# A transformer block of two FP4 feed-forwards around attention on one core: another order of attention's steps, other score banks, and a woven start of attention

## The edit

Tables and helpers. `TOGETHER` lists feed-forward steps (f.) and attention steps (a.) in one row; `together` runs one iteration of each phase woven by it. A 2 in FFN_TO_ATT stands for that: the feed-forward's loop ends at 13, and its iterations 13 to 16 are woven with attention's 0 to 3.

```diff
@@ ATT_LAG = {step: lag ...
     "lnS lnA lnE",
-    "lnN xT bias stack qk split",
-    "v",
-    "S0 S1 S2 S3 S4 S5 S6 S7",
-    "S8 S9 S10 S11 nmS nm ST0",
-    "ST1 ST2 ST3 ST4 ST5 AV0 ST6 ST7 AV1 ST8 ST9 ST10 ST11 AV2",
-    "AV3 oT0 oT1 yT",
-    "wo",
+    "lnN bias xT xTc qk c1 split c2",
+    "third stack v",
+    "",
+    "S0 S1 S2 S3 S4 S5 S6 S7 S8 S9 S10 S11",
+    "nmS nm ST0 ST1 ST2 ST3 ST4",
+    "ST5 ST6 ST7 ST8 ST9 ST10 ST11 AV0 AV1 AV2 AV3 oc0 oc1",
+    "oT0 oT1 n0 n1 yT yTc wo wa",
@@ ATT_ORDER
-ST1 ST2 S8 lnN AV3 S9 v S10 ST3 xT wo S11 nmS ST4 ST5 AV0 ST6 oT0 ST7 bias nm stack S0 qk AV1
-split S1 S2 ST8 ST9 lnS S3 oT1 ST10 lnA S4 lnE ST11 S5 yT ST0 S6 AV2 S7
+nmS ST5 S0 AV0 oT0 third  ST6 lnN n0 S1  ST7 nm S2 stack  ST8 S3 AV1 bias
...
-FFN_TO_ATT = [0, 1, 0, 0, 1, 0, 1, 0, 1, 1, 1, 1, 1]
-ATT_TO_FFN = [0, 0, 0, 1, 0, 1, 0, 1, 0, 1, 0, 1]
+XT_TURNS = 2
+NM_TURNS = ATT_UNROLL - 1
+FFN1_END = 13
+FFN_TO_ATT = [2, 2, 2, 2, 0, 1, 0, 1, 0, 1, 1]
+TOGETHER = """
+f.xT a.lnN f.lnS f.hq a.xT f.lnA f.lnE f.xq f.gu0 a.xTc f.xr f.hr a.third a.stack f.h0 a.qk f.hT0 a.c1 f.gu1
+a.lnS f.lnN f.hT1 a.split f.dn f.h1 a.lnA a.lnE a.bias a.c2 a.v
+""".split()
+ATT_TO_FFN = [0, 1, 0, 1, 0, 0, 0, 1, 0, 1, 0, 1]
-ATT_BANK = {"xT": "at0", "qk": "at0", "v": "at1", "nm": "at1", "oT0": "at0", "oT1": "at1", "yT": "at1", "wo": "at1"}
-ATT_BANK.update({f"S{c}": f"s{c % 2}" for c in range(CHUNKS)})
+ATT_BANK = {"oT0": "at0", "oT1": "at0", "yT": "at0", "wo": "at0", "nm": "at1", "xT": "at1", "qk": "at1", "v": "at1"}
+ATT_BANK.update({f"S{c}": f"s{c % 3}" for c in range(CHUNKS)})
-ATT_BANK.update({f"AV{g}": f"ot{g % 2}" for g in range(GROUPS)})
+AV_BANK = "ot0"
...
+def together(ffn, att, ffn_it, att_it):
+    for name in TOGETHER:
+        if name[0] == "f":
+            ffn.step(name[2:], ffn_it, ffn_it)
+        else:
+            att.step(name[2:], att_it, att_it)
...
-        ffn1_ps = FfnBanks(gate=(st0, s0), up=(at1, s1), xT=at0, hT=(ot0, ot1), dn=st1)
-        ffn2_ps = FfnBanks(gate=(s1, st1), up=(st0, ot0), xT=s0, hT=(ot1, at0), dn=at1)
+        ffn1_ps = FfnBanks(gate=(s0, s2), up=(s1, st0), xT=st1, hT=at0, dn=ot0)
+        ffn2_ps = FfnBanks(gate=(s0, at1), up=(s1, s2), xT=at1, hT=st0, dn=st1)
```

The steps' own code. Attention's steps are cut finer (xTc, c1, c2, third, oc, n, yTc, wa are the copies, casts and additions that were inside xT, qk, split, AV, oT, yT and wo), so that each engine's part has its own place. Heads share strips, and the weights of q and k are copied in a head order that fits:

```diff
-            nc.gpsimd.tensor_copy(wqk[:, :, :, :].rearrange("c n d h -> c n h d"),
-                                  wqkvo[:, 0:2, :].rearrange("c n (h d) -> c n h d", d=D)).then_inc(wqk_ready, 1)
+            for n in range(2):
+                for half in range(2):
+                    nc.gpsimd.tensor_copy(
+                        wqk[:, n].rearrange("c d (g p i) -> c g p i d", p=2, i=HG)[:, :, half],
...
-                    nc.scalar.copy(oT[:, s % OT_TURNS, g, :], ps[:, 0:T]).then_inc(done, 1)
+                    nc.scalar.copy(oT[:, s % OT_TURNS, pair, :], att_ps[AV_BANK][:, 0:T]).then_inc(taken["AV"], 1)
...
-                        dve.wait_ge(nm_step, 4 * b)
+                        dve.wait_ge(nm_step, 4 * (b - 1) + 2)
...
@@ x_transpose (second feed-forward)
+                        pe.wait_ge(silu_ready[1], n)
...
@@ h_transpose
-                        if base or not first(b, 1):
-                            pe.wait_ge(hT_read[j], 2 * n)
+                        if j:
+                            pe.wait_ge(hT_read[0], 2 * (n + 1))
+                        elif base or not first(b, 1):
+                            pe.wait_ge(hT_read[1], 2 * n)
...
@@ attend: heads of two groups meet in one strip, the second adds to the first
+                def window(s, j, i):
+                    head = 2 * HG * pair + 2 * i + half
+                    at = VW * head + (0 if half else SLOT)
+                    return v_stack[:, s, j, at:at + VW]
...
-                        nc.tensor.matmul(ps[VW * h:VW * h + VW, 0:T], v_stack[:, s, 0, HG * g + h, :],
-                                         probs[:, slot + h // 2, T * (h % 2):T * (h % 2) + T], start=True, stop=False,
+                        nc.tensor.matmul(ps[VW * h:VW * h + VW, 0:T], window(s, 0, h),
+                                         probs[:, slot + h // 2, T * (h % 2):T * (h % 2) + T], start=(half == 0), stop=False,
...
@@ o_transpose
-                    for g in range(GROUPS):
+                    for g in range(PAIRS):
```

More of the change, by code:

```diff
@@ L136, with __init__ @@
 class Pipeline:
-    def __init__(self, order, lag, unroll, batches, steps):
+    def __init__(self, order, lag, unroll, batches, steps, end=None):
         self.order, self.lag, self.unroll, self.batches, self.steps = order, lag, unroll, batches, steps
@@ L145, in __init__, with step @@
         self.start = depth + 1
-        self.end = self.start + (batches - self.start) // unroll * unroll
+        self.end = end or self.start + (batches - self.start) // unroll * unroll
         self.stop = batches + depth
+    def step(self, name, it, turn):
+        b = it - self.lag[name]
+        if name in self.steps and not (isinstance(it, int) and not 0 <= b < self.batches):
+            self.steps[name](b, (turn - self.lag[name]) % self.unroll, it)
     def iteration(self, it, turn):
         for name in self.order:
-            b = it - self.lag[name]
-            if name in self.steps and not (isinstance(it, int) and not 0 <= b < self.batches):
-                self.steps[name](b, (turn - self.lag[name]) % self.unroll, it)
+            self.step(name, it, turn)
     def peeled(self, its):
@@ L174, in all_phases @@
     ffn2.peeled(range(ffn2.end, ffn2.stop))
+def together(ffn, att, ffn_it, att_it):
+    assert all(att_it < att.lag[name] for name in att.order if f"a.{name}" not in TOGETHER)
+    for name in TOGETHER:
[3 more added lines that the diff above has]
+            att.step(name[2:], att_it, att_it)
 def hand_over(a, b, mix):
@@ L541, in a_x_copy @@
                 ps, done = wait_filled("xT", b)
-                if not first(b, 1):
-                    act.wait_ge(filled["v"], b)
-                nc.scalar.copy(a_xT[:, :], ps[:, 0:T]).then_inc(done, 1)
+                if not first(b, XT_TURNS):
+                    act.wait_ge(filled["v"], b - XT_TURNS + 1)
+                nc.scalar.copy(a_xT[:, s % XT_TURNS, :], ps[:, 0:T]).then_inc(done, 1)
             def first_parts(b, s, it):
@@ L855, in transpose_down @@
                     rows = P if t < KT - 1 else KLAST
-                    last = nc.tensor.transpose(banks[3][0:rows, C * t:C * t + C], wd[:, t, 0:rows], ident[:, :])
+                    last = nc.tensor.transpose(banks[7][0:rows, C * t:C * t + C], wd[:, t, 0:rows], ident[:, :])
                 last.then_inc(wT_filled, 1)
@@ L862, in x_transpose @@
                     n = b + base
-                    if base and first(b, 1):
-                        pe.wait_ge(taken["S"], CHUNKS * NB)
+                    if base:
+                        if first(b, 1):
+                            pe.wait_ge(taken["nm"], NB)
+                        pe.wait_ge(silu_ready[1], n)
                     pe.wait_ge(xquant.ready, n + 1)
@@ L906, in down @@
                     if base and first(b, 1):
[L907 removed]
+                        pe.wait_ge(taken["ST"], CHUNKS * NB)
                     for j in range(NT):
@@ L1006, in attend @@
             def attend(g):
-                def f(b, s, it):
-                    ps, done = bank_for(f"AV{g}", b, it)
+                pair, half = g // 2, g % 2
+                def window(s, j, i):
+                    head = 2 * HG * pair + 2 * i + half
+                    at = VW * head + (0 if half else SLOT)
+                    return v_stack[:, s, j, at:at + VW]
+                def f(b, s, it):
+                    ps = att_ps[AV_BANK]
+                    if half == 0:
+                        if g == 0 and first(b, 1):
+                            pe.wait_ge(x_ready, NB)
+                        else:
+                            pe.wait_ge(taken["AV"], PAIRS * b + pair)
                     if g == 0:
```

100 lines of the change are left out of this document (54 added, 46 removed).

## The program it belongs to

```python
x = x + 0.5 * ffn(layernorm(x), w_gate, w_up, w_down)
x = x + attn(layernorm(x), Wq, Wk, Wv, Wo, bo)     # A = QK^T / sqrt(8), masked, softmax, A V, Wo, + bo
x = x + 0.5 * ffn(layernorm(x), w_gate, w_up, w_down)
# ffn: h = silu(fp4(x) @ fp4(w_gate).T) * (fp4(x) @ fp4(w_up).T);  fp4(h) @ fp4(w_down).T
# fp4: blocks of 16, scale = max|x| / 6, values rounded to 0, .5, 1, 1.5, 2, 3, 4, 6 times scale
```

## Where the time went without the edit

| | us |
|---|---|
| median of three timed runs (lowest, highest) | 548.26 (543.59, 550.89) |
| the profiled execution's own time | 552.34 |
| its span, first to last instruction | 550.5 |
| busy: PE, DVE, ACT, POOL | 451.1, 431.7, 311.5, 247.5 |

### Profiler output for the unedited kernel

How to read it: one execution, slowest core, us unless ns; L and a number is a source line. 1 busy time by engine, 2 the same in 40 slices (tenths; PEclk the granted TensorE clock), 3 DMA queues, 4 the chain that set the end, 5 groups by cost and what they waited for, 6 DMA issues and landing times.

```text
span 550.5 us, 13010 instructions
## 1 busy us (share of the span) xinstructions
PE 451.1 (82%) x3689; PEld 318.3 (58%) x3689; DVE 431.7 (78%) x1221; ACT 311.5 (57%) x746; POOL 247.5 (45%) x447
## 2 busy tenths in 40 slices
PE   0767787787467899999999999999888578878785
PEld 0445565565354566666776667676545355555564
DVE  6799999998426668777777778878747999999982
ACT  2245544554342567777777777776575455445542
POOL 3244434452322356655555565554463444344421
PEclk9979989899696689999999999999989999898997
DMA  7500000000245524344334444441000000000001
GB/s 214 166 0 3 0 0 0 0 0 1 65 117 161 151 83 121 98 129 128 108 109 126 126 124 123 108 113 40 3 4 2 1 20 20 19 19 10 19 19 30
DMA packets 30525, 35.50 MB, mean 64 GB/s; under 512 B 1683, under 2 KB 27283, under 8 KB 28179
## 3 DMA queue, kind: packets, MB, share of 16 engines
q1 hardware_dynamic: 30483, 34.99, 22.8%
HBM read 21.91 MB, written 10.49 MB: 59 GB/s over the span
## 4 chain that ended last, share of the span: by engine, by line
PE 37%; issue 25%; DVE 23%; POOL 6%; ACT 5%; DMA 2%; DVEq 1%; POOLq 1%; ACTq 0%
PE bank L973 6%; PE bank L1015 5%; PE bank L970 5%; DVE nm L796 5%; PE bank L1001 5%; POOL hq_out L419 4%; PE bank L950 3%; PE bank L912 2%; PE bank L1019 2%; DVE hq_normed L646 2%; DMA q_stack<-nmT 2%; DVE hq_amax L635 2%; PE bank L882 2%; PE bank L883 1%; PE bank L957 1%
## 5 line engine op out<-in xcount | busy, mean ns | idle before, releaser
L796 DVE TENSOR_REDUCE nm<-bank 128x2 f32<-128x512 f32 (+1 forms) x192 | 128.6, 686 | 39.9 <-PE bank L973 37.1
L454 POOL TENSOR_SCALAR_AFFINE_SELECT probs<-probs 128x256 f32<-128x256 f32 (+1 forms) x192 | 91.5, 486 | 69.2 <-ACT probs L578 65.5
L578 ACT ACTIVATE probs<-bank 128x512 f32<-128x512 f32 x192 | 108.6, 596 | 22.9 <-PE bank L1001 21.4
L912 PE MATMUL bank<-wdT,f_hT 128*128 128x128 f32 (+1 forms) x384 | 61.1, 298 | 35.9 <-ACT f_hT L523 35.5
L912 PEld LDWEIGHTS bank<-wdT,f_hT 128*128 128x128 f32 (+1 forms) x384 | 50.4, 200 | 46.0 <-ACT f_hT L523 26.5
L973 PE MATMUL bank<-k_stack,q_stack 72*128 72x256 bf16 (+1 forms) x512 | 76.6, 253 | 0.0
L882 PE MATMUL bank<-wguT,f_xT 128*128 128x352 f32 x128 | 57.6, 535 | 20.7 <-ACT f_xT L505 20.7
L1001 PE MATMUL bank<-q_stack,k_stack 75*128 75x256 bf16 (+1 forms) x512 | 68.4, 252 | 5.0 <-ACT probs L578 3.3
L970 PE MATMUL bank<-causal,ident_bf 128*128 128x256 bf16 (+1 forms) x192 | 62.4, 325 | 4.6 <-DVE nm L796 4.3
L484 ACT ACTIVATE hq_magic<-hq_exps 128x704 bf16<-128x704 bf16 x32 | 25.3, 790 | 65.2 <-DVE hq_exps L655 65.2
L408 POOL TENSOR_TENSOR fln_mean_neg<-fln_mv,minus_one 128x2 f32<-128x2 f32 x32 | 6.3, 197 | 118.1 <-DVE fln_var_eps L685 118.1
(11 more groups left out here) (122 smaller groups left out, 924.0 us busy)
## 6 DMA issues: line engine op xcount, KB each, us to landing
q_stack<-q_parts SPq DMA_DIRECT2D x16, 576.0 KB
k_stack<-k_parts SPq DMA_DIRECT2D x16, 576.0 KB
q_parts<-qk_parts SPq DMA_DIRECT2D x16, 192.0 KB, 2.1
k_parts<-qk_parts SPq DMA_DIRECT2D x16, 192.0 KB, 2.4
v_stack<-zeros_bf SPq DMA_DIRECT2D x1, 2048.0 KB, 10.0
k_parts<-qk_parts SPq DMA_DIRECT2D x16, 128.0 KB, 2.3
out_dram<-x_all SPq DMA_DIRECT2D x16, 128.0 KB, 1.8
q_stack<-nmT SPq DMA_DIRECT2D x16, 24.0 KB
```

The lines of the kernel that those rows point to most:

```text
L454: nc.gpsimd.affine_select(out=v, in_=v, compare_op=ALU.is_ge, fill=0.0, base=0, pattern=[[0, heads], [1, P]], channel_multiplier=-1).then_ ...
L578: nc.scalar.activation(probs[:, c, :], ps[:, :], ACT.Exp, scale=SCALE).then_inc(done, 1)
L796: nc.vector.tensor_reduce(nm[:, j, h0:h0 + n], ps[:, :].rearrange("p (h k) -> p h k", h=n), AX_X, ALU.max, negate=True).then_inc(done, 1)
L912: last = nc.tensor.matmul(ps.dn[:, C * j:C * j + C], f_hT[0:k, t, P * j:P * j + P], wdT[0:k, t, :], start=(t == 0), stop=False)
```

## Measured

New time over old: 0.9659, so faster.

The changed kernel takes 529.0 us (median of 4 runs, 528.82 to 529.12) against 548.58 for the four runs of the kernel before beside it (543.59 to 550.89): a ratio of 0.9659, 95% interval 0.9601 to 0.9717. Forecast were 524.0 us and a range of 508 to 540. The profiled execution has a span of 527.3 us, where the sum had 526.5. That close a total hides two large errors of opposite sign.

| piece | before | predicted | after | after minus predicted |
|---|---|---|---|---|
| head, to feed-forward 13 | 99.0 | 99.0 | 97.4 | -1.6 |
| fill, to the first looped attention iteration | 132.5 | 110.6 | 104.3 | -6.3 |
| loop, 8 iterations | 119.8 | 111.2 | 109.7 | -1.5 |
| drain, to feed-forward 5 of the second | 87.0 | 93.6 | 106.0 | +12.4 |
| tail | 112.1 | 112.1 | 109.9 | -2.2 |

What follows compares the result with a forecast made beforehand. VectorE was taken to bound the feed-forward and TensorE the attention loop, with neither busy between. Pieces of 99.0 + 110.6 + 111.2 + 93.6 + 112.1 gave a 526.5 us span, 24.0 less, so 524 from the median; range 508 to 540.

Steps and rivals of the forecast that it cites:

- The loop: Eight looped attention iterations: 13.9 us a batch instead of 14.98, 111.2 us instead of 119.8, a gain of 8.6.
- The strips' 0.44 us: Attention loop: heads sharing accumulator strips halve the transposes of each oT step, saving TensorE 0.44 us a batch.
- The two waits of 0.31 us: Attention loop: TensorE's waits before split-maxima transposes and a score chunk both vanish, saving 0.62 us a batch.
- The woven iterations: Fill, feed-forward 13 to 16 with attention steps inside: ScalarE sets 9.8 us each, 37.4 us for the four.
- The fill, the rest: Feed-forward 17 to attention 7: brings the fill to 105.6 us, plus 5 for low clock, 110.6 against 132.5.
- my first rival: TensorE stays near 1.2 GHz through attention 6 and 7, adding 13 us: 537 us; chance 0.14.
- My rival of the weave in series: Fill: the four woven iterations take as long as both kinds in series, losing 12 of 22 us: 536; chance 0.06.
- The drain: Loop's end to feed-forward 5 of the second: more work left there, 93.6 us against 87.0, a loss of 6.6.
- 51.4 + 4.5: Drain: 51.4 us of TensorE work in attention 16 to 19, plus 4.5 for the two feed-forward pieces between.
- Head and tail: Up to feed-forward 13, and from feed-forward 5 of the second: carried over unchanged at 99.0 and 112.1 us.
- ScalarE as the bound: Woven iterations take 12.2 us instead of 9.8 and the loop keeps 14.5 a batch: 536 us; chance 0.09.
- One bank for two groups: hT copies lie open in 32 feed-forward iterations (20.2 us), oT copies in 16 batches (11.8): 556 us; chance 0.04.

Runs made afterwards that it cites:

- the run with two: The changed kernel with the score chunks on two banks instead of three, all else kept: 536.05 us, ratio 0.9802 to the kernel before.
- The serial fill: The changed kernel with only the weave undone, attention's first iterations standing whole between the feed-forward's last ones: 544.74 us, ratio 0.9961 to the kernel before.
- the kernel with the woven drain: The changed kernel with feed-forward 1 to 3 of the second woven step by step into attention 20 to 22: 524.24 us, ratio 0.9581 to the kernel before.
- the changed kernel's other trace: Trace from the changed kernel run once more, unaltered, beside later kernels on one chip: 530.29 us, ratio 0.9706 to the kernel before.
- the run on the kernel before: The kernel before with one edit, both hT halves of the feed-forward sharing one bank: 545.81 us beside 547.88, ratio 0.9978.
- the run with the old mix: The changed kernel with the last attention and first second-feed-forward iterations mixed as in the kernel before: 529.28 us, ratio 0.9657 to the kernel before.

## Looking back

### Why the prediction was right, and where it was not

- **Time and range: right,** and partly by luck: the fill came out 6 us shorter than forecast, the drain 12 longer.
- **The loop: right.** 13.71 us against 13.9. The strips' 0.44 us was measured by doubling them. The two waits of 0.31 us are gone; of their 0.62 us a batch the third bank is worth 0.25 by the run with two; the rest, and 0.2 us that I did not foresee, I put down to the new spacing, which no run took apart.
- **The woven iterations: mechanism right, length too small.** 40.2 us against 37.4; the 5.75 us wait is gone. I had VectorE and ScalarE in the sum and left GpSimd's queue out; its third part held VectorE for 2.18 and 2.02 us. With that mended the cast behind the projection is next, 1.06 us, as it was already in iteration 14.
- **The fill, the rest: the clock was mis-sized.** I allowed 5 us for a low clock; the row of the fill stands at 0.97. Iterations 17 to attention 5 took 35.5 us against 37.9, and from there 28.6 against 30.3. The deeper point: I counted the weave as covered latency only. The serial fill shows that 10.8 of the weave's 16.3 us are the clock: the mechanism of my first rival, as a gain.
- **Order and weave: wrong split.** My rival of the weave in series put 12 of the fill's 22 us on the weave; it was 16.3 of 28.2. For the other 10 my text named no cause. The serial fill shows it: it is itself 11.9 us shorter than before's (120.7 against 132.5), as steps moved an iteration later (S0 to S7 from lag 3 to 4, ST5 to ST11 from 5 to 6), and 121 TensorE instructions fewer lie in it. The drain, where I had named the deeper order, has 82 more.
- **The drain: the term that failed.** 106.0 against 93.6. Attention 16 to 19, with two feed-forward pieces, took 61.8 us (311.37 to 373.17) where I had 51.4 + 4.5. In the kernel with the woven drain, which has none of these pieces there, the four take 51.9 (311.61 to 363.48, same markers), so 51.4 was right; the pieces cost 9.9 and not 4.5, as I had priced the wait (1.51 us in the earlier trace rows, 1.79 and 1.90 now) and neither the slow matmuls behind it nor a second wait of 1.19 us for the maxima. In the changed kernel's other trace, where no slow matmuls follow the first stop, the four iterations took 58.7 us (310.64 to 369.37), so 6.9 for the pieces: even then more than 4.5. Feed-forward 2 with attention 21 took 15.0 against 9.5, for the same reason (the row at 390.39: a wait of 1.63, then matmuls at half speed) and for 1.32 us in which TensorE idles ahead of the gate matmuls at 384.56. The chain of attention 22 with feed-forward 3 took 12.7, against 8.3 + 3.5.
- **Head and tail: an open 3 us.** I carried both over unchanged. They are 3.8 us shorter since before has three feed-forward iterations of 8.4 us with the clock at 0.80 (first row below an ordinary one, then such a one, of the kernel before), which after lacks; 3 of the 23.2 us are that. It may be chance or the change's: none of the twelve traces with the changed feed-forward has such an iteration in head or tail, and the two with the old one have three and one. No run takes apart which of its edits would do it.

```profile
61.00:68.42 7.42, 5.81 (x32) 4.21 (x32) 7.24 (x25) 3.93 (x12) 3.44 (x6) 1.00 0.00 0
68.42:76.85 8.43, 7.00 (x32) 5.08 (x32) 7.33 (x26) 4.04 (x12) 4.36 (x6) 0.80 0.00 0
```

- **Rivals.** Low clock through attention 6 and 7: did not come. ScalarE as the bound: not in the loop (79.34 busy of 109.66). Weave in series: refuted by the serial fill, 16 us slower. One bank for two groups: for the hT halves its price is zero by the run on the kernel before; the test of oT's shared accumulator alone was not made, but the loop at TensorE's own busy time leaves it no room.

### What to carry to other kernels

In a software pipeline of few turns, price fill and drain together: putting steps a turn later shortens the one and lengthens the other, and here the drain gave back 19.0 us of the 22.1 that fill (11.9) and loop (10.2) had gained without the weave. Where two phases meet, mix them instruction by instruction and not piece by piece; both ends were worth it (16 and 10 us), more than half of it by TensorE's clock in the traces compared. List every engine's queue in such a weave, GpSimd's too, and look for single buffers whose last reader stands late in one.

### What the runs showed of the hardware

A stop of TensorE can cost more than it lasts, and whether it does differs between executions of one kernel. Behind the stop of 1.79 us at 329.51 the same matmuls took 0.63 us instead of 0.39 until about 336. In the changed kernel's other trace the same stop of 1.78 us is followed by matmuls at full speed, and the low clock comes only behind the next:

```profile
328.79 0.39 PE L1045 MATMUL bank<-q_stack,k_stack 75*128 75x256 bf16 x2 [1.78 <-ACT probs L618]
...
329.56 0.39 PE L1017 MATMUL bank<-k_stack,q_stack 72*128 72x128 bf16 x4
...
346.06 0.63 PE L1017 MATMUL bank<-k_stack,q_stack 72*128 72x128 bf16 x4
```

So the two feed-forward pieces cost 9.9 us in one execution and 6.9 in the other, where TensorE's waits for them add to 4.9 in both (1.79, 1.90 and 1.19). The wait of 2.01 us in the woven fill did the same: full speed behind it in after, the low one in the run with the old mix. That the time of an execution goes with its clock shows in before, too: of its executions beside the run with one hT bank, one of 542.57 us has a granted clock of 0.959 and one of 550.45 us has 0.944.

Short spells at the low level of 1.2 GHz come also in the steady feed-forward of the kernel before, where TensorE is busy 5.8 of 7.4 us: they lengthen an iteration by 1.0 us.
